# Adding the residual of the last normalisation while the output bank is emptied

**Profile.** How to read it: one execution, slowest core, us unless ns; L and a number is a source line. 1 busy time by engine, 2 the same in 40 slices (tenths; PEclk the granted TensorE clock), 3 DMA queues, 4 the chain that set the end, 5 groups by cost and what they waited for, 6 DMA issues and landing times.

```text
span 712.1 us, 11325 instructions
## 1 busy us (share of the span) xinstructions
PE 673.6 (95%) x3049; PEld 543.5 (76%) x3049; DVE 619.9 (87%) x1253; ACT 424.6 (60%) x867; POOL 457.5 (64%) x287
## 2 busy tenths in 40 slices
PE   7797999999999999989999999999999999999995
PEld 6576788777887778876887778877788768888883
DVE  5887999889888998879988898879988899895684
ACT  4355557565765567645775557655676547755653
POOL 4646677557765576646675567655766577667772
PEclk8998999999999999999999999999999999999999
DMA  5420000000000000100001000100000000000000
GB/s 214 132 87 1 0 16 1 1 1 1 0 31 1 0 1 1 31 0 0 0 1 29 0 0 0 30 2 0 1 0 30 0 0 0 15 1 1 0 16 15
DMA packets 7156, 11.88 MB, mean 17 GB/s; under 512 B 576, under 2 KB 4672, under 8 KB 7104
## 3 DMA queue, kind: packets, MB, share of 16 engines
q1 hardware_dynamic: 6816, 11.04, 4.6%
q10 hardware_dynamic: 288, 0.30, 0.1%
HBM read 9.25 MB, written 2.10 MB: 16 GB/s over the span
## 4 chain that ended last, share of the span: by engine, by line
PE 59%; POOL 15%; issue 13%; DVE 9%; ACT 2%; DMA 1%; DVEq 0%; POOLq 0%; SPq 0%; ACTq 0%
POOL work L806 15%; PE y_ps L331 6%; PE y_ps L333 6%; PE y_ps L332 6%; PE gate_ps L331 5%; PE gate_ps L332 5%; PE up_ps L331 5%; PE gate_ps L333 5%; PE up_ps L333 5%; PE up_ps L332 5%; PE a_ps L331 1%; PE a_ps L333 1%; PE a_ps L332 1%; DVE hid_lo L902 1%; DVE work L887 1%
## 5 line engine op out<-in xcount | busy, mean ns | idle before, releaser
L806 POOL TENSOR_TENSOR work<-work,comb 128x512 f32<-128x512 f32 x255 | 412.4, 1628 | 215.4 <-DVE work L887 211.3
L902 DVE TENSOR_TENSOR hid_lo<-work,hid_hi 128x512 fp32r<-128x512 f32 x264 | 255.9, 970 | 0.0
L587 ACT ACTIVATE work<-gate_ps 128x512 f32<-128x512 f32 x248 | 149.2, 602 | 154.1 <-PE gate_ps L333 153.2
L887 DVE TENSOR_TENSOR work<-work,up_ps 128x512 f32<-128x512 f32 x248 | 169.1, 682 | 47.4 <-ACT work L587 27.9
L597 ACT CAST hid_hi<-work 128x512 fp32r<-128x512 f32 x264 | 163.6, 620 | 23.4 <-POOL work L806 22.1
L331 PE MATMUL y_ps<-hid_hi,moe_hi 128*128 128x512 f32 x264 | 106.8, 405 | 6.6 <-ACT hid_hi L597 5.6
L333 PE MATMUL y_ps<-hid_hi,moe_lo 128*128 128x512 f32 x264 | 104.4, 395 | 0.0
L332 PE MATMUL y_ps<-hid_lo,moe_hi 128*128 128x512 f32 x264 | 103.3, 391 | 0.0
L331 PE MATMUL gate_ps<-xn_hi,moe_hi 128*128 128x512 f32 x248 | 99.0, 399 | 0.0
L331 PE MATMUL up_ps<-xn_hi,moe_hi 128*128 128x512 f32 x248 | 98.7, 398 | 0.0
L332 PE MATMUL gate_ps<-xn_lo,moe_hi 128*128 128x512 f32 x248 | 98.6, 398 | 0.0
(11 more groups left out here) (180 smaller groups left out, 868.1 us busy)
## 6 DMA issues: line engine op xcount, KB each, us to landing
work<-moe_w_in SPq DMA_DIRECT2D x9, 704.0 KB, 4.1
xt<-x_t_in SPq DMA_DIRECT2D x8, 256.0 KB, 2.7
out<-z_out SPq DMA_DIRECT2D x8, 256.0 KB, 2.2
shared<-proj_in SPq DMA_DIRECT2D x1, 352.0 KB, 3.0
row<-rows_in ACTq DMA_DIRECT2D x1, 288.0 KB, 6.0
col<-cols_in ACTq DMA_DIRECT2D x1, 7.0 KB, 3.2
```

Source lines behind the costliest of these rows:

```text
L587: act.activation(silu[step % S], banks(side, step)[0][:, :], ACT.Silu)\
L806: pool.tensor_tensor(hid[k], hid[k], comb[:, :], ALU.mult).then_inc(s_scaled, 1)
L887: dve.tensor_tensor(hid[slot(side, step)], silu[step % S], banks(side, step)[1][:, :], ALU.mult).then_inc(s_prod, 1)
L902: dve.tensor_tensor(hid_lo[step % S][:, :], hid[k], hid_hi[k][:, :], ALU.subtract)\
```

**Starting point.**

| what | value |
|---|---|
| time, median of 3 runs (lowest to highest) | 711.47 us (710.38 to 713.67) |
| the profiled execution's own time | 713.85 us |
| its span | 712.1 us |
| TensorE matmul busy | 673.6 us (95%), 3049 instructions |
| VectorE busy | 619.9 us (87%), 1253 instructions |
| ScalarE busy | 424.6 us (60%), 867 instructions |
| GpSimd busy | 457.5 us (64%), 287 instructions |
| chain that ended last, by engine | PE 59%, POOL 15%, issue 13%, DVE 9%, ACT 2% |

**Task.**

```python
def _layernorm(x, axis=-1, eps=1e-05):
    m = jnp.mean(x, axis=axis, keepdims=True)
    v = jnp.var(x, axis=axis, keepdims=True)
    return (x - m) / jnp.sqrt(v + eps)
...
x = _layernorm(x + _L0_attn_ref(x, ...), axis=-1)
x = _layernorm(x + _L0_ffn_ref(x, ...), axis=-1)   # ffn: shared + routed experts
```

**Modification.** The two matmuls that put the residual into `y_ps` at step 5 are gone, and so is ScalarE's copy of the bank at step 4. At step 4 VectorE adds `y_ps` and `xn_hi` into `z`; at step 6 GpSimd adds `xn_lo` to `z` in place. For the last batch VectorE does both, after its last `hidden_lo`. The first down matmul of a batch now starts the accumulation and waits until VectorE has read the bank. The residual is no longer centred.

```diff
@@ TensorE
-            def residual(b, side):
-                wait(pe, s["z"], b)
-                pe.matmul(y_ps[:, :], centre[:, :], xn_hi[side][:, :], start=True, stop=False)
-                pe.matmul(y_ps[:, :], centre[:, :], xn_lo[side][:, :], start=False, stop=False)
-
             def down(b, side, step):
+                if step == 0:
+                    wait(pe, s["ytaken"], b)
                 pe.wait_ge(s_hhi, chunks_done(b, step))
                 pe.wait_ge(s_hlo, chunks_done(b, step))
                 last = three(y_ps[:, :], *weights(2, step), hid_hi[slot(side, step)][:, :],
-                             hid_lo[step % S][:, :], start=False, stop=(step == NS - 1))
+                             hid_lo[step % S][:, :], start=(step == 0), stop=(step == NS - 1))
...
-                    if step == LAG:
-                        residual(b, side)
@@ ScalarE
-            def take_y(b):
-                act.wait_ge(s_down, chunks_done(b, NS - 1))
-                act.copy(z[:, :], y_ps[:, :]).then_inc(s["z"], 1)
...
-                    if ACT_AT["take_y"] == here:        # (4, BEHIND)
-                        take_y(b - 1)
...
-            take_y(NB - 1)
@@ GpSimd
+            def add_low(b, side):
+                pool.wait_ge(s["ytaken"], b + 1)
+                pool.tensor_tensor(z[:, :], z[:, :], xn_lo[side][:, :], ALU.add)\
+                    .then_inc(s["z"], 1)
...
                 for step in range(NS):
+                    if step == 6 and not first:
+                        add_low(b - 1, 1 - side)
                     if step >= 1 and not (last and step == NS - 1):
                         scale(b, side, step)
@@ VectorE
+            def take_y(b, side):
+                dve.wait_ge(s_down, chunks_done(b, NS - 1))
+                wait(dve, s["zt"], b)
+                dve.tensor_tensor(z[:, :], y_ps[:, :], xn_hi[side][:, :], ALU.add)\
+                    .then_inc(s["ytaken"], 1)
...
             def between(b, side, first, last, here):
                 n = b + 1
+                if here == (4, AMID) and not first:
+                    take_y(b - 1, 1 - side)
...
                 hidden_lo(NB - 1, 1, step)
+            take_y(NB - 1, 1)
+            dve.wait_ge(s["ytaken"], NB)
+            dve.tensor_tensor(z[:, :], z[:, :], xn_lo[1][:, :], ALU.add).then_inc(s["z"], 1)
             dve.wait_ge(s["zsq"], NB)
```

More of the change, by code:

```diff
@@ L199, in post_ln_block @@
                  "cen cent csq xntok xnt xnhi xnlo rtp th score gmax gtop gpad gleft gon mask "
-                 "ktop keps tsum kpad tinv kleft pick combt combp comb z zt zcopy zsq zout "
+                 "ktop keps tsum kpad tinv kleft pick combt combp comb z zt zcopy zsq zout ytaken "
                  "zhalf").split()
@@ L271, in post_ln_block @@
         ACT_AT = dict(
-            split_x=(0, AHEAD), take_weights=(1, AMID), take_y=(4, BEHIND),
+            split_x=(0, AHEAD), take_weights=(1, AMID),
             square_kv_0=(2, BEHIND), square_kv_1=(3, BEHIND), split_q=(4, AMID),
```

**Effect.** Change in run time: +1.1%.

The changed kernel took 719.08 us (median of 4 runs, 718.83 to 721.02), the kernel before 711.03 us (4 runs, 710.38 to 713.67): a ratio of 1.011, 95% interval 1.0085 to 1.0135. Slower, 1.1 us above the likeliest value of the prediction and inside its range. With more runs of the kernel before, beside the experiments, its median was 712.45 us (19 runs) and 711.54 us (13 runs), so the loss lies between 6.6 and 7.5 us by these. The profiled executions differ by 5.4 us: spans of 717.5 and 712.1 us.

The account below looks back on a forecast made before the run. VectorE, nearly full right behind the change, was taken as the limit there, not 95% busy TensorE. 6.3 us over seven batches + 0.8 at the end - 0.5 for the first batch = 6.6 us, so 718 us, range 711.5 to 724.0.

Parts of the forecast that it names:

- What TensorE saves turns into waiting: Step 5: two matmuls fewer save 0.46 us per batch, 3.7 us over 8, most becoming more waiting for VectorE.
- The addition costs VectorE about 0.6 to 0.7 us and need not wait for its bank: Step 4: a 128x512 addition like the product's 0.69 us; the bank is complete when the product ends, so no wait.
- The low part loses its turn to GpSimd, about 0.7 us: Step 4: GpSimd's scale starts ahead of VectorE's low part, which loses some 0.7 us, partly hidden under the addition.
- Of 0.7 to 1.4 us per batch, 0.9 reach the end, in seven batches: VectorE reaches its full stretch 0.7 to 1.4 us late; about 0.9 us per batch assumed to reach the end, 6.3 us.
- GpSimd's low addition costs little: Step 6: GpSimd's addition of the residual's low part falls into its idle time and should cost little.
- At the end two VectorE operations in place of a copy cost 0.8 us: Kernel end: two VectorE operations, about 1.4 us, replace a 0.60 us copy, 0.8 us more.
- That TensorE, 95% busy, is the limit: Whole kernel: VectorE makes up its delay, 3.7 us come back less 0.8 at the end, 708.5 us; no separate chance.
- That the added VectorE operation's own time is the whole price: Step 4, rival in the scale-wait follow-up: time goes with the added operation or TensorE's wait, 719 us or more; no chance.

**Why the prediction was right.**

The measured cause. The change made the kernel slower because of one stretch in each of six batches, the second to the seventh, in which VectorE is full and TensorE waits for it. The stretch is the five steps from the one in which the output bank is emptied, and it took 14.58 us before and 15.69 us after. That is 6.7 us; what else changed nearly cancels (0.87 us more at the end, 0.57 less in the last batch, 0.14 less in the start-up), 6.8 us in all. Inside, the new addition stands between VectorE's product and its low part (the subtraction that leaves the low half of the hidden values). GpSimd's scale is released by the product and so gets in ahead of the low part: the low part then took 1.40 instead of 0.68 us. From this step's product to the next one it was 1.98 us before and 3.13 after. With the addition moved behind the low part, and also with the addition in its place and GpSimd's scale made to wait for the low part, it was 2.40 us. So 0.73 of the 1.15 us are the lost turn and 0.42 the addition itself (0.60 us, less 0.17 us of idle time that it used up). With the scale made to wait, all operations of the change are kept and the kernel took 700.5 instead of 719.1 us; with the addition moved it took 702.7 us. Both gained far more than the 0.73 us per batch, because later low parts won their turns too.

Point by point:

- *What TensorE saves turns into waiting.* Right. Two matmuls less per batch (0.46 us), alone in the kernel before, gave 712.1 against 712.5 us; the full 3.7 us would have given 708.8. The stretch stayed at 14.58 us. In the full change they came back only where VectorE was not the limit, 0.57 us in the last batch. The prediction had given 0.46 us to the first batch and nothing to the last; but in the first the stretch was 13.26 us before and after, three of its low parts having lost their turns in both.
- *The addition costs VectorE about 0.6 to 0.7 us and need not wait for its bank.* Right: it took 0.68 us and started 0.60 us behind the product's start, with no idle time.
- *The low part loses its turn to GpSimd, about 0.7 us.* Right: 1.40 against 0.68 us in each of the six batches. In these traces VectorE's subtraction of two SBUF tiles and GpSimd's operation on two SBUF tiles seem never to advance together: about 100 times in each trace (99 to 116) the low part is second, and every time it ends 0.54 to 0.56 us after GpSimd's operation; where the scale is second, it takes 1.67 to 1.89 instead of 1.29 us. The Trainium skill, in "SBUF — State Buffer", section "Who interferes with whom", says why: an instruction of VectorE with two SBUF inputs contends with a GpSimd instruction that reads SBUF, and one of them fully blocks. By that rule the addition, with one input from PSUM, does not contend, and the trace agrees: the addition took 0.68 us and the scale beside it 1.29, neither longer than alone.
- *Of 0.7 to 1.4 us per batch, 0.9 reach the end, in seven batches.* The size was 1.11 us, and there were six such batches. The last one has no attention to prepare and VectorE is not full in it: it lost the same turn (1.38 us instead of 0.69), and its stretch still fell from 10.88 to 10.40 us. Two errors of opposite sign: 6.3 us forecast, 6.7 measured. The 0.9 us were assumed between two bounds and not worked out, so that the total came within 1.1 us is in part luck; the mechanism held.
- *GpSimd's low addition costs little.* Right where it stands: without it 719.1 us, the same. The profile spoke against it twice, with 1% of the chain that ended last and with more waits of TensorE put down to ScalarE's high part (12.1 us against 5.6). Both were misleading: without the addition these waits are 12.2 us, and in one of the longest the high part had been ready for over 6 us and it was VectorE's low part that ended last.
- *At the end two VectorE operations in place of a copy cost 0.8 us.* Measured 0.87 us.

What the prediction did not see: the four lost turns that were there already, in steps 5 to 8 of the kernel before (1.80 us each instead of 0.68, 1.1 us a turn), depend on what happens in step 4. The stretch is not a sum that a change only adds to. With the low additions left out, the order of step 4 alone takes it from 15.7 to 13.9 us; with GpSimd's low addition in place, from 15.7 to 12.4, which is 19 us over the kernel.

Two rivals fell. That TensorE, 95% busy, is the limit, by the run without the two matmuls. That the added VectorE operation's own time is the whole price, by the run with the one wait, which keeps it; it is 0.42 of 1.15 us.

Left open: why the low part of step 5 is first in one kernel and second in another at almost the same distances. When it was first, GpSimd's start was 0.75 to 0.76 us and VectorE's 0.79 us behind the product's start; when it was second, 0.77 and 0.80 us in the kernel before and 0.75 and 0.79 us in the kernel after. It went the same way in all six batches of each profiled execution, so it is hardly chance, but no run varied it alone. In the first batch it was first in the kernel before and second when the two matmuls alone were taken out (1.81 instead of 0.68 us), though nothing on VectorE or GpSimd had been changed. So a change can win or lose 1.1 us in this way without touching either engine. The kernel before with a wait of GpSimd for the low part was not tried, so how much of the 700.5 us is owed to the change at all is not known.

**What to carry to other kernels.**

Before adding an operation to VectorE, look at what GpSimd does next to it. Where both read SBUF, an operation slipped between a release and the dependent pair can cost a turn (here 0.73 us where it was put in, and 1.1 us for each later one) on top of its own time, even if it is not slowed itself. Price a change of order by reading the second engine's start beside the first's, fix the order by a wait where it matters, and count in how many batches the stretch really is full.

**What the runs showed that I had not expected.**

- One wait on GpSimd, which makes its scale of step 4 start 1.3 us later (2.05 instead of 0.77 us behind the product's start), brought 18.6 us (719.1 to 700.5), because VectorE then won its turns in steps 4 and 5 and its low part was only 0.7 and 0.1 us longer than alone in steps 6 and 7.
- GpSimd's extra addition of 1.3 us made the stretch of six batches shorter, 12.43 against 13.86 us, once the low part came first in step 4; with the scale first it changed nothing (15.69 and 15.70 us).
- A write of zeros by VectorE (128x256, 0.27 us), put between the product and the low part in the kernel before, did not let GpSimd in: the scale's record began at 314.79, ahead of the low part's at 314.91, and yet it was the scale that took 1.89 us and the low part 0.63. The Trainium skill, in "SBUF — State Buffer", section "Who interferes with whom", says that issue order decides who blocks. By the starts in this trace it was the later one that went first, so here the two differ, or the record's start is not the moment at which the turn is taken.
